# Token-ordered rows with their gate, scatters of slots only, and a new SyncE order, in an adaLN block with routed experts

## The chip, the cores and the metric

One core of one Trainium2 chip. The metric is the device time of one execution in microseconds (us). The kernel before was timed in three runs, and one more execution was profiled.

## The reference

16 batches of 512 tokens of 256 numbers, float32. Cut to what is computed:

```python
mod = (silu(c) @ wmod).reshape(16, 6, 1, -1)
sa, ca, ga, sb, cb, gb = (mod[:, i] for i in range(6))
ga, gb = sign(ga) * max(abs(ga), 0.25), sign(gb) * max(abs(gb), 0.25)
h = layernorm(x) * (1 + ca) + sa
q, k, v = split(h @ Wqkv + bqkv); q, k = q / norm(q), k / norm(k)
x = x + ga * ((q * sum_over_tokens(k * v)) @ Wout + bout)
h = layernorm(x) * (1 + cb) + sb
scores = softmax(h @ router_w); weights, experts = top_k(scores, 2)
for k in (0, 1):      # of 8 experts, each with 1024 places per choice, filled in token order
    ffn += weights[:, k] * scatter_back(gelu(gather(h) @ w1[e]) @ w2[e])
return x + gb * (ffn + bias)
```

## The kernel before, in words

Two stages, one after the other. All float32 products are made of three passes of a split operand (high and low parts).

**Stage 1**, `attend_and_route` (to about 575 us of the span), is a software pipeline over 16 batches. `pipeline` (L225) runs on each engine a list of (function, offset) over steps n from -3 to 17; a function with offset -1 works in step n on batch n-1, so every engine has its own order within a step. VectorE (DVE) takes the statistics of x (L805), later computes x1, the sum after attention (L898, four pieces), the gated Wout (L880, L887), the router's choice (L955 to L991, among them L961 and L984), the four products k*v (L853), the slot numbers (L1014 to L1048), the weights of the choices (L1007) and last h2c (L950). TensorE (PE) makes q, k, v (k and v of a tile end with the bias matmul L622, over 48 rows), the output projection (L673 to L675) and transposes; ScalarE does norms and copies. GpSimd (POOL) has in each step, in this order: `residual` (L367, x1 + gate*bias, stored to `out` by SyncE), `x_gated` (L376, the xg that x1 of the batch after next needs), `shifted` (L384 to L390, h = h2c + shift, with the token number beside it) and `scatter` (L354): eight indirect DMAs that copy rows of 1040 bytes (h, token, gate row, two weights) to their slot in `expert_in`, in DRAM. Slots without a token must hold zeros and the number NOTOK, so 16 stores of 1040 KB clear `expert_in` first.

SyncE (SP) issues the other transfers from a hand-written list. `ahead(n)` (L295): load x of batch n+3 (`xt`, three buffers), load its gate row, store the residual of batch n, load the gates of batch n+3. The gates' load waits for `h2_ready` of batch n+1, that is for `shifted`; the x load of the next `ahead` stands behind it in the queue.

**Stage 2**, `experts`, works through 32 blocks of 512 slots, four per expert. A block is turned by TensorE (`turn_x`, L1229), goes through `hidden(m, q)` and, one block later, `result(m-1, q)`, q from 0 to 3, interleaved: hidden q, then result q. `turn_x(m+1)` stands after hidden(m, 0). SyncE loads block m+2 into `xin` (520 KB). POOL copies the slots' numbers out (L1131, L1132), gathers the gate row of each slot (`gb`, L1141), gathers what `out` holds so far (`so_far`, L1149), and scatters y (L1156) back to `out`; each of them is four indirect DMAs. VectorE makes g_lo (L1296), y (L1307) and y + so_far (L1314), and once per expert the low parts of the next weights (L1286, L1291). The two blocks of one choice of one expert touch different tokens, so `so_far` of an odd block can be read before the scatter of the block ahead of it; that of an even block cannot.

Of the kernel before, what the change touches and what calls it, by code (L numbers as in the profile page):

```python
# [13 lines left out]
P = 128  # L14
# [9 lines left out]
TOK, SEL, W0 = range(3)  # L24
RW = D + 4
# [10 lines left out]
def adaln_moe_kernel(nc, x, Wqkv, bqkv, Wout, bout, router_w, w1, w2, ffn_bias, cond, wmod, out):  # L36
# [5 lines left out]
    expert_in = nc.dram_tensor("expert_in", (E * K * CAP, RW), F32, kind="Internal").ap()  # L42
    in_blocks = expert_in.rearrange("(m p j) d -> m p j d", p=P, j=J)

    with ExitStack() as whole:
# [17 lines left out]
        with ExitStack() as first:  # L63
            sb, ps, sem = tensors(first)
            attend_and_route(nc, sb, ps, sem, x_rows, Wqkv, bqkv, Wout, bout, router_w, ffn_bias, cond, wmod,
                             gates_dram, out_rows, expert_in, ident, w1, w2, w1_raw, w2_raw)
        with ExitStack() as second:
            sb, ps, sem = tensors(second)
            experts(nc, sb, ps, sem, w1, w2, w1_raw, w2_raw, in_blocks, ident, gates_dram, out_flat)


def attend_and_route(nc, sb, ps, sem, x_rows, Wqkv, bqkv, Wout, bout, router_w, ffn_bias, cond, wmod,
                     gates_dram, out_rows, expert_in, ident, w1, w2, w1_raw, w2_raw):
    ZROWS = 8
# [18 lines left out]
    pick_r = sb("pick_r", [P, B], F32R)  # L93
# [13 lines left out]
    zeros = sb("zeros", [P, ZROWS, RW])  # L107
# [37 lines left out]
    h2 = sb("h2", [P, 3, J, RW])  # L145
# [36 lines left out]
    zeros_out, gates_out = map(sem, "zeros_out gates_out".split())  # L182
# [7 lines left out]
      gates_ready wq_hi wq_lo bkv_clear bkv_hi bkv_ready pick_ready zeros_ready rows_mod st1_ready mv1_ready  # L190
# [8 lines left out]
    ZSTORES = ROWS // (P * ZROWS)  # L199

# [7 lines left out]

    def h2_of(m, par):

        return h2[:, 2] if m == B - 1 else h2[:, par]

# [21 lines left out]
    with nc.Block() as block:  # L234
        @block.sync
        def _(sp):
# [25 lines left out]
            def store_zeros(z):  # L262
                per = P * ZROWS
                sp.dma_start(expert_in[z * per:(z + 1) * per, :].rearrange("(p r) d -> p r d", p=P),
                             zeros[:, :, :]).then_inc(zeros_out, 16)
# [15 lines left out]
            sp.wait_ge(s["zeros_ready"], 2)  # L281
            for z in range(0, 5):
                store_zeros(z)
# [7 lines left out]
            for m in (1, 2):  # L291
                load_gates(m)
            for z in range(5, 9):
                store_zeros(z)

            def ahead(n):
                if n + 3 < B:
                    load_x(n + 3)
                    load_bout_gate(n + 3)
                if n < 2:  # L300
                    for z in range(9 + 4 * n, min(13 + 4 * n, ZSTORES)):
                        store_zeros(z)
                store_resid(n, n // 2, n % 2)
                if n + 3 < B:
                    load_gates(n + 3)
# [6 lines left out]
            for n in range(B - 4, B):  # L312
                ahead(n)

            sp.wait_ge(first_w_in, 32)
            for par in (0, 1):
                sp.wait_ge(resid_out[par], 16 * B // 2)

        @block.gpsimd
        def _(pool):  # L320
# [19 lines left out]
            pool.memset(zeros[:, :, :], 0.0).then_inc(s["zeros_ready"], 1)  # L340
            pool.wait_ge(s["zeros_ready"], 1)
            pool.memset(zeros[:, :, D + TOK].bitcast(U32), NOTOK).then_inc(s["zeros_ready"], 1)
# [36 lines left out]

            def shifted(m, i, par):  # L380

                if 1 < m < B - 1:
                    pool.wait_ge(scattered[par], 16 * J * K * i)
# [976 lines left out]
```

## Time and profile before

| | us |
|---|---|
| runs, in rising order | 1334.07, 1342.16, 1344.67 |
| median of the three | 1342.16 |
| the profiled execution | 1350.15 |
| its span in the profile | 1348.1 |
| mean granted TensorE clock | 0.894 |

Busy shares of the span: TensorE 87%, its weight loads 76%, GpSimd 51%, VectorE 48%, ScalarE 42%. These are averages over two stages that differ: what an edit is worth is read from the stage it is in. In timelines, a row that stands for several instructions (x4) gives the start of the first and the time that they take together; the bracket at its end is how long the engine had been idle and what released it. "<- issue" means that the profile shows nothing it waited for. SPq and POOLq are the instruction queues of SyncE and GpSimd. The time at which a matmul ends is modelled, since matmuls overlap: their spacing is read from starts.

### The profile page before, as it was taken

The page shows a single profiled execution, that of the slowest core. Times are in us where ns is not written, and L with a number is a line of the kernel's source. Part 1 is how long each engine was busy: PE and PEld are TensorE (multiplying, and loading weights), DVE is VectorE, ACT ScalarE, POOL GpSimd, SP SyncE. Part 2 cuts the span into 40 slices and gives each one's busy share as a digit, 9 for nine tenths or more (in the row PEclk, how much of TensorE's full clock was granted, in tenths as well). Part 3 has the DMA queues.
Part 4 walks back from the last instruction along what each step waited for, and adds up shares of the span by engine and source line. Part 5 has one row for each costly group of instructions (what it writes and reads, how often), then busy time and mean ns, then how long its engine had stood idle before and what let it go on. Part 6 is the DMA issues. An engine that isn't in the chain of part 4 may idle for free.

```text
span 1348.1 us, 19293 instructions
## 1 busy us (share of the span) xinstructions
PE 1169.4 (87%) x7158; PEld 1024.9 (76%) x7158; DVE 653.4 (48%) x1504; ACT 561.9 (42%) x901; POOL 693.3 (51%) x675
## 2 busy tenths in 40 slices
PE   7867777777777688379999999999999999999996
PEld 4755566656666576369999999999999999999995
DVE  6555555565555366444435344344344354453432
ACT  4444444444444344155334444344344453444331
POOL 1217444444444335662555755665575566557555
PEclk9787877787777779579999999999999999999998
DMA  8743222222222411252324324324234233223212
GB/s 319 315 150 119 87 87 87 87 88 90 87 84 87 143 53 64 90 189 79 109 89 145 113 70 145 107 78 156 79 116 137 91 124 119 89 82 115 75 59 74
DMA packets 53116, 150.94 MB, mean 112 GB/s; under 512 B 11029, under 2 KB 21608, under 8 KB 50976
## 3 DMA queue, kind: packets, MB, share of 16 engines
q1 hardware_dynamic: 28448, 83.10, 17.8%
q0 software_dynamic: 24576, 66.62, 14.3%
q8 instruction: 57, 0.93, 0.3%
q14 instruction: 35, 0.29, 0.1%
HBM read 91.12 MB, written 59.34 MB: 112 GB/s over the span
## 4 chain that ended last, share of the span: by engine, by line
PE 56%; DMA 0%; DVE 0%; issue 0%; ACT 0%; POOL 0%; POOLq 0%
PE ps_y L1257 9%; PE ps_y L1259 9%; PE ps_y L1258 9%; PE ps_h L1243 9%; PE ps_h L1245 9%; PE ps_h L1244 9%; PE ps_x L1229 2%; DMA xin<-expert_in 0%; DVE xT_lo L1281 0%; ACT xT_hi L1186 0%; POOL out_dram L1156 0%; DVE y L1307 0%; DVE y L1314 0%; POOLq L1156 0%
## 5 line engine op out<-in xcount | busy, mean ns | idle before, releaser
L1296 DVE TENSOR_TENSOR g_lo<-g,g_hi 128x1024 fp32r<-128x1024 f32 x128 | 156.9, 1226 | 409.1 <-ACT g_hi L1205 409.1
L1201 ACT ACTIVATE g<-ps_h 128x1024 f32<-128x1024 f32 x128 | 131.2, 1025 | 413.0 <-PE ps_h L1245 413.0
L1257 PE MATMUL ps_y<-w_hi,g_hi 128*128 128x256 f32 x1024 | 291.6, 285 | 0.7 <-issue 0.7
L1259 PE MATMUL ps_y<-w_hi,g_lo 128*128 128x256 f32 x1024 | 288.5, 282 | 0.0
L1258 PE MATMUL ps_y<-w_lo,g_hi 128*128 128x256 f32 x1024 | 287.9, 281 | 0.0
L1156 POOL DMA_INDIRECT out_dram<-y,ids x128 | 136.7, 1068 | 207.6 <-DVE y L1314 173.8
L1243 PE MATMUL ps_h<-xT_hi,w_hi 128*128 128x512 f32 x512 | 203.3, 397 | 2.5 <-DVE xT_lo L1281 2.5
L1245 PE MATMUL ps_h<-xT_hi,w_lo 128*128 128x512 f32 x512 | 202.7, 396 | 0.0
L1244 PE MATMUL ps_h<-xT_lo,w_hi 128*128 128x512 f32 x512 | 202.1, 395 | 0.0
L1257 PEld LDWEIGHTS ps_y<-w_hi,g_hi 128*128 128x128 f32 x1024 | 192.8, 188 | 4.9 <-issue 0.8
L1258 PEld LDWEIGHTS ps_y<-w_lo,g_hi 128*128 128x128 f32 x1024 | 193.1, 189 | 4.3
L1259 PEld LDWEIGHTS ps_y<-w_hi,g_lo 128*128 128x128 f32 x1024 | 192.6, 188 | 0.0
L1149 POOL DMA_INDIRECT so_far<-out_dram,ids x128 | 148.4, 1159 | 62.7 <-issue 34.5
L1141 POOL DMA_INDIRECT gb<-gates_dram,ids x128 | 154.2, 1205 | 38.5 <-issue 33.8
L354 POOL DMA_INDIRECT expert_in<-h,row x128 | 125.4, 980 | 65.6 <-issue 38.5
L390 POOL TENSOR_TENSOR h<-h2c,gates 128x1024 f32<-128x1024 f32 x15 | 35.7, 2377 | 200.7 <-DVE h2c L950 200.7
L1205 ACT ACTIVATE g_hi<-g 128x1024 fp32r<-128x1024 f32 x128 | 135.8, 1061 | 4.1
L684 PE MATMUL ps_T<-ident,x 128*128 128x128 f32 x128 | 30.0, 412 | 119.6 <-DVE x L898 119.2
L684 PEld LDWEIGHTS ps_T<-ident,x 128*128 128x128 f32 x128 | 23.7, 213 | 121.1 <-DVE x L898 121.1
L1245 PEld LDWEIGHTS ps_h<-xT_hi,w_lo 128*128 128x128 f32 x512 | 96.7, 189 | 22.8
L1243 PEld LDWEIGHTS ps_h<-xT_hi,w_hi 128*128 128x128 f32 x512 | 96.9, 189 | 19.9 <-issue 2.8
L1244 PEld LDWEIGHTS ps_h<-xT_lo,w_hi 128*128 128x128 f32 x512 | 97.3, 190 | 17.2
(175 smaller groups left out, 1953.4 us busy)
## 6 DMA issues: line engine op xcount, KB each, us to landing
expert_in<-zeros SPq DMA_DIRECT2D x16, 1040.0 KB, 13.2
xin<-expert_in SPq DMA_DIRECT2D x32, 520.0 KB, 3.6
w_raw<-in_L_ffn_w SPq DMA_DIRECT2D x16, 1024.0 KB, 5.9
gates<-gates_dram SPq DMA_DIRECT2D x16, 640.0 KB, 4.3
xt<-in_L_attn_x SPq DMA_DIRECT2D x16, 512.0 KB, 5.6
out_dram<-resid SPq DMA_DIRECT2D x16, 512.0 KB, 2.7
bout_gate<-gates_dram SPq DMA_DIRECT2D x16, 128.0 KB, 5.5
expert_in<-h,row POOLq DMA_INDIRECT x128, 2.7
```

Source lines behind the costliest of these rows:

```text
L1141: pool.indirect_dma_start(out=gb[:, m % 2, j], out_offset=None, in_=gates_dram, in_offset=index(m, j, SEL)).then_inc(gb_in[m % 2], 16)
L1149: pool.indirect_dma_start(out=so_far[:, m % 2, j], out_offset=None, in_=out_flat, in_offset=index(m, j, TOK), bounds_check=B * T - 1, oob_ ...
L1156: pool.indirect_dma_start(out=out_flat, out_offset=index(m, j, TOK), in_=y[:, m % 2, j], in_offset=None, bounds_check=B * T - 1, oob_is_er ...
L1201: act.activation(g[:, q % 2], ps_h[:, q % 2], ACT.Gelu_apprx_tanh).then_inc(g_ready, 1)
L1205: act.activation(g_hi[:, m % 2, 2 * q:2 * q + 2], g[:, q % 2], ACT.Copy).then_inc(ghi_ready, 1)
L1243: pe.matmul(to, w1_hi[:, w, c, fs], xT_hi[:, par, c], start=(c == 0), stop=False)
L1244: pe.matmul(to, w1_hi[:, w, c, fs], xT_lo[:, par, c], start=False, stop=False)
L1245: last = pe.matmul(to, w1_lo[:, w, c, fs], xT_hi[:, par, c], start=False, stop=(c == C - 1))
L1257: pe.matmul(to, g_hi[:, par, f, rows], w2_hi[:, w, f], start=(f == 0), stop=False)
L1258: pe.matmul(to, g_hi[:, par, f, rows], w2_lo[:, w, f], start=False, stop=False)
L1259: last = pe.matmul(to, g_lo[:, par, f, rows], w2_hi[:, w, f], start=False, stop=(f == FC - 1))
L1296: dve.tensor_tensor(g_lo[:, m % 2, 2 * q:2 * q + 2], g[:, q % 2], g_hi[:, m % 2, 2 * q:2 * q + 2].bitcast(F32), ALU.subtract).then_inc(glo ...
```

## The change

1. **Rows and slots apart.** h goes once per token, in token order, by a plain SyncE DMA (`store_h2`) to `token_rows`, a DRAM tensor of 8193 rows of 2 KB: 256 numbers of h and, beside them, 256 of that batch's gate gb (`store_gb`, DRAM to DRAM). POOL's scatter carries 8 bytes, token and weight, to `slots`. The 16 clearing stores are replaced by one of 128 KB and one of a row for NOTOK.
2. **POOL order in stage 1.** `shifted` stands behind `scatter`; the token numbers have their own stage.
3. **SyncE order.** x and its gate row are loaded for batch n+4, behind the residual of n-1, and the gates behind both.
4. **Bias matmul.** `pick_r` is a full 128 x 128 for each batch, instead of a broadcast column of 48 rows.
5. **Stage 2 gathers its input.** POOL's `gather_rows` (four indirect DMAs of 2-KB rows, three buffers) brings h and gate together; `gb`, `xin` and the two copies go. SyncE loads only slots (16 KB a block). `turn_x(m+1)` moves from behind hidden(m, 0) to behind hidden(m, 2), the split of the next expert's weights from q = 2 to q = 1. `so_far` has one buffer instead of two, so its gather for block m waits for the sums of block m-1. In the last block the adds stand one result later.

```diff
             def scatter(m, i, par):
                 if m == 0:
-                    pool.wait_ge(zeros_out, 16 * ZSTORES)
+                    pool.wait_ge(empty_out, 16)
                 pool.wait_ge(s["ids_ready"], m + 1)
-                pool.wait_ge(s["h2_ready"], m + 1)
...
-                        pool.indirect_dma_start(out=expert_in,
+                        pool.indirect_dma_start(out=slots,
                                                 out_offset=bass.IndirectOffsetOnAxis(ap=at, axis=0),
-                                                in_=h2_of(m, par)[:, j], in_offset=None,
+                                                in_=slot[:, par, j, k], in_offset=None,
...
-            pipeline(pool, [(residual, -1), (x_gated, 1), (shifted, -1), (scatter, -1)])
+            pipeline(pool, [(residual, -1), (x_gated, 1), (tokens, -1), (scatter, -1), (shifted, -1)])
...
             def ahead(n):
...
+                if n > 0:
+                    store_resid(n - 1, (n - 1) // 2, (n - 1) % 2)
+                if n + 4 < B:
+                    load_x(n + 4)
+                    load_bout_gate(n + 4)
+                if n > 0:
+                    store_h2(n - 1)
+                if n + 2 < B:
+                    load_gates(n + 2)
+                if n < B:
+                    store_gb(n)
...
-                    last = pe.matmul(to, pick_r[0:48, m:m + 1].broadcast_to([48, P]), bkv_r[0:48, :],
+                    last = pe.matmul(to, pick_r[:, m], bkv_r[:, :],
                                      start=False, stop=True)
...
+            def gather_rows(m):
+                pool.wait_ge(slot_in[m % DEEP], 16 * (m // DEEP + 1))
+                after(pool, y_ready, J * (m - RDEEP + 1))
+                for j in range(J):
+                    pool.indirect_dma_start(out=rows[:, m % RDEEP, j], out_offset=None, in_=token_rows,
+                                            in_offset=token(m, j)).then_inc(rows_in[m % RDEEP], 16)
...
-                after(pool, sum_ready, J * (m - 1))
...
+                after(pool, sum_ready, J * m)
...
-            for m in range(1, M):
+            for m in range(2, M + 1):
                 if m % NB:
-                    gather_so_far(m)
-                scatter(m - 1)
+                    scatter(m - 2)
                 if m + 1 < M:
-                    meta(m + 1)
+                    gather_rows(m + 1)
+                gather_so_far(m - 1)
                 if m % NB == 0:
-                    gather_so_far(m)
-                if m + 1 < M:
-                    gather_gates(m + 1)
+                    scatter(m - 2)
             scatter(M - 1)
...
                 for q in range(PAIRS):
                     hidden(m, q)
-                    if q == 0 and m + 1 < M:
+                    if q == 2 and m + 1 < M:
                         turn_x(m + 1)
```

SyncE, a step in the middle of stage 1. Before:

```order
L260 DMA out_dram<-resid 128x1024
L250 DMA gates<-gates_dram 128x1280
L245 DMA xt<-in_L_attn_x 128x1024
L255 DMA bout_gate<-gates_dram 128x256
```

Now:

```order
L253 DMA out_dram<-resid 128x1024
L238 DMA xt<-in_L_attn_x 128x1024
L248 DMA bout_gate<-gates_dram 128x256
L257 DMA token_rows<-h 512x1x256
L243 DMA gates<-gates_dram 128x1280
L261 DMA token_rows<-gates_dram 512x256
```

The load of x stands ahead of everything that waits for h, and two stores to `token_rows` have joined the queue.

GpSimd, a step of stage 1. Before (`h` is h2, its add is L390):

```order
L367 TENSOR_TENSOR resid<-x,gates 128x1024
L376 TENSOR_TENSOR xg<-xt,bout_gate 128x1024
L384 IOTA h 128x4
L386 MEMSET h 128x4
L390 TENSOR_TENSOR h<-h2c,gates 128x4x256
L354 DMA expert_in<-h,row 16384x260 x8
```

Now, two steps, so that what follows the scatters is seen:

```order
L368 TENSOR_TENSOR resid<-x,gates 128x1024
L377 TENSOR_TENSOR xg<-xt,bout_gate 128x1024
L384 IOTA slot 128x8
L355 DMA slots<-slot,row 16384x2 x8
L393 TENSOR_TENSOR h<-h2c,gates 128x1024
L368 TENSOR_TENSOR resid<-x,gates 128x1024
L377 TENSOR_TENSOR xg<-xt,bout_gate 128x1024
```

The add of h has moved from ahead of the eight scatters to behind them, next to the two adds of the following step.

GpSimd, two blocks in the middle of stage 2, with its waits. Before (`ids` are the copied slot numbers):

```order
L1156 DMA out_dram<-y,ids 8192x256 [waits sum_ready] x4
L1131 COPY ids<-xin 128x8 [waits y_out1,xin_in1]
L1132 COPY share<-xin 128x8
L1149 DMA so_far<-out_dram,ids 128x256 [waits sum_ready,y_out1]
L1149 DMA so_far<-out_dram,ids 128x256 x3
L1141 DMA gb<-gates_dram,ids 128x256 [waits y_ready,meta_ready]
L1141 DMA gb<-gates_dram,ids 128x256 x3
L1149 DMA so_far<-out_dram,ids 128x256 [waits sum_ready]
L1149 DMA so_far<-out_dram,ids 128x256 x3
L1156 DMA out_dram<-y,ids 8192x256 [waits sum_ready] x4
```

Now (`slot_e` is the block's slots; the eight scatters are those of an even block m, four, and of the odd block behind it, four):

```order
L1159 DMA out_dram<-y,slot_e 8192x256 [waits sum_ready] x8
L1144 DMA rows<-token_rows,slot_e 128x512 [waits y_ready,slot_in2]
L1144 DMA rows<-token_rows,slot_e 128x512 x3
L1152 DMA so_far<-out_dram,slot_e 128x256 [waits sum_ready,y_out1]
L1152 DMA so_far<-out_dram,slot_e 128x256 x3
L1144 DMA rows<-token_rows,slot_e 128x512 [waits y_ready,slot_in3]
L1144 DMA rows<-token_rows,slot_e 128x512 x3
L1152 DMA so_far<-out_dram,slot_e 128x256 [waits sum_ready]
L1152 DMA so_far<-out_dram,slot_e 128x256 x3
```

In an odd block the gather of the next block's rows stands behind four scatters that wait for sums.

## Rows read from the trace of the kernel before

**Rows 1.** Windows view: us busy (count) of each engine, granted clock, DMA

```profile
516.00:520.00 4.00, 3.54 (x8) 2.26 (x9) 1.40 (x4) 0.08 (x1) 0.00 (x0) 0.57 0.00 0
900.00:1000.00 100.00, 100.00 (x652) 90.81 (x651) 43.93 (x61) 43.33 (x41) 62.03 (x61) 1.00 0.34 110
```

**Rows 2.** Waits view, whole span: total us, times, longest; then SyncE's queue

```profile
DVE st L805 <- DMA xt<-in_L_attn_x: 112.4, 13, 16.8
...
PEld ps_kv L622 <- issue: 24.5, 64, 0.7
SPq L250 <- POOL h L390: 246.6, 13, 20.5
```

**Rows 3.** Timeline of VectorE: start, us of row, line, operation, idle before it

```profile
63.19 1.27 DVE L898 SCALAR_TENSOR_TENSOR x<-ps_qo,rq,xg 128x256 f32<-128x256 f32 x3 [3.31 <-PE ps_qo L675]
...
475.58 0.88 DVE L898 SCALAR_TENSOR_TENSOR x<-ps_qo,rq,xg 128x256 f32<-128x256 f32 x2
```

**Rows 4.** Timeline of all engines, stage 1, one step

```profile
323.17 0.38 SPq L245 DMA_DIRECT2D xt<-in_L_attn_x  x1
...
328.69 1.41 DVE L805 BATCH_NORM_STATS2 st<-xt 128x6 f32<-128x256 f32 x4 [8.43 <-DMA xt<-in_L_attn_x]
```

**Rows 5.** Timeline of VectorE, then GpSimd, stage 1, the step without the x wait

```profile
494.27 0.42 DVE L853 TENSOR_TENSOR kv<-ps_kv,k_sb 128x256 f32<-128x256 f32 x1 [0.93 <-ACT k_sb L470]
...
496.44 0.17 DVE L1007 TENSOR_TENSOR h<-shares,h 128x4 f32<-128x4 f32 x1
...
500.57 1.66 DVE L898 SCALAR_TENSOR_TENSOR x<-ps_qo,rq,xg 128x256 f32<-128x256 f32 x4 [2.82 <-PE ps_qo L675]
...
509.73 0.19 DVE L961 TENSOR_TENSOR logits<-scaled_log,rest_log 128x32 f32<-128x32 f32 x1
...
511.14 4.67 DVE L984 TENSOR_TENSOR chosen<-top_no 128x8 f32<-128x8 uint32 x1
...
515.99 0.75 DVE L853 TENSOR_TENSOR kv<-ps_kv,k_sb 128x256 f32<-128x256 f32 x2
...
522.35 0.42 DVE L853 TENSOR_TENSOR kv<-ps_kv,k_sb 128x256 f32<-128x256 f32 x1 [0.93 <-ACT k_sb L470]
...
511.07 2.41 POOL L367 TENSOR_TENSOR resid<-x,gates 128x1024 f32<-128x1024 f32 x1
```

**Rows 6.** Timeline of VectorE, then GpSimd, setup

```profile
33.40 2.44 DVE L768 TENSOR_TENSOR router_cb<-mod_cols,router_sb 128x128 f32<-128x128 f32 x1
...
33.26 4.81 POOL L376 TENSOR_TENSOR xg<-xt,bout_gate 128x1024 f32<-128x1024 f32 x2 [28.42 <-DMA bout_gate<-gates_dram]
```

**Rows 7.** Timeline of TensorE, start of stage 2

```profile
578.94 1.97 PE L1229 MATMUL ps_x<-ident,xin 128*128 128x128 f32 x8 [22.79 <-DMA xin<-expert_in]
```

**Rows 8.** Timeline of TensorE, GpSimd and VectorE, one block of stage 2

```profile
878.80 0.39 PE L1243 MATMUL ps_h<-xT_hi,w_hi 128*128 128x512 f32 x1
...
881.59 1.04 PE L1229 MATMUL ps_x<-ident,xin 128*128 128x128 f32 x8
...
885.31 0.39 PE L1243 MATMUL ps_h<-xT_hi,w_hi 128*128 128x512 f32 x1
...
886.31 0.97 POOL L1156 DMA_INDIRECT out_dram<-y,ids  x1 [0.30 <-issue]
...
898.48 2.56 POOL L1141 DMA_INDIRECT gb<-gates_dram,ids  x1 [0.30 <-issue]
...
897.93 2.29 DVE L1286 TENSOR_TENSOR w_lo<-w_raw,w_hi 128x2048 fp32r<-128x2048 f32 x1 [0.18 <-ACT w_hi L1191]
```

**Rows 9.** DMA view, issues: KB each, median us from issue to landing

```profile
xin<-expert_in SPq DMA_DIRECT2D x32, 520.0 KB, 3.6
...
gb<-gates_dram,ids POOLq DMA_INDIRECT x128, 3.3
```

**Rows 10.** Timeline of VectorE, then GpSimd, last block

```profile
1324.16 1.42 DVE L1314 TENSOR_TENSOR y<-y,so_far 128x256 f32<-128x256 f32 x4
...
1337.36 0.97 POOL L1156 DMA_INDIRECT out_dram<-y,ids  x1 [0.91 <-DVE y L1314]
```

More of the change, by code:

```diff
@@ L23 @@
 ROWS = K * HALF
-TOK, SEL, W0 = range(3)
-RW = D + 4
+TOK, SHARE = range(2)
+MW = 2
 NOTOK = B * T
@@ L280, in _ @@
             load_x(2)
-            sp.wait_ge(s["zeros_ready"], 2)
-            for z in range(0, 5):
-                store_zeros(z)
+            sp.wait_ge(s["empty_ready"], 2)
+            sp.dma_start(slots.rearrange("(p r) w -> p r w", p=P), empty[:, :, :]).then_inc(empty_out, 16)
+            sp.dma_start(token_rows[B * T:B * T + 1, :], no_token[:, :]).then_inc(no_token_out, 16)
             sp.wait_ge(s["gates_ready"], 1)
@@ L290, in _ @@
                 load_bout_gate(m)
[L291 to L294, printed above, removed]
+            load_gates(1)
+            load_x(3)
+            load_bout_gate(3)
             def ahead(n):
[L297 to L305, printed above, removed]
+                if n > 0:
[9 more added lines that the diff above has]
+                    store_gb(n)
             for n in range(B - 4):
@@ L311, in _ @@
             sp.dma_start(w2_raw[:, :, :], w2[0].rearrange("(c p) d -> p c d", p=P)).then_inc(first_w_in, 16)
-            for n in range(B - 4, B):
+            for n in range(B - 4, B + 1):
                 ahead(n)
             sp.wait_ge(first_w_in, 32)
+            sp.wait_ge(no_token_out, 16)
+            sp.wait_ge(gb_out, 16 * B)
             for par in (0, 1):
                 sp.wait_ge(resid_out[par], 16 * B // 2)
+                sp.wait_ge(h2_out[par], 16 * B // 2)
         @block.gpsimd
@@ L1060, in _, with experts @@
                      (-2, setup), (-1, rest_of_setup))
-def experts(nc, sb, ps, sem, w1, w2, w1_raw, w2_raw, in_blocks, ident, gates_dram, out_flat):
-    DEEP = 4
+def experts(nc, sb, ps, sem, w1, w2, w1_raw, w2_raw, token_rows, slots, ident, out_flat):
+    DEEP, RDEEP = 4, 3
     w1_hi = sb("w1_hi", [P, 2, C, F], F32R)
@@ L1068, in experts @@
     w2_lo = sb("w2_lo", [P, 2, FC, D], F32R)
-    xin = sb("xin", [P, 2, J, RW])
-    ids = sb("ids", [P, DEEP, J, 2], U32)
-    share = sb("share", [P, DEEP, J, K])
+    slot = sb("slot_e", [P, DEEP, J, MW])
+    rows = sb("rows", [P, RDEEP, J, 2 * D])
     xT_hi = sb("xT_hi", [P, 2, C, BLK], F32R)
@@ L1076, in experts @@
     g_lo = sb("g_lo", [P, 2, FC, BLK], F32R)
-    gb = sb("gb", [P, 2, J, D])
-    so_far = sb("so_far", [P, 2, J, D])
+    so_far = sb("so_far", [P, J, D])
     y = sb("y", [P, 2, J, D])
@@ L1087, in experts @@
     w1hi_ready, w1lo_ready, w2hi_ready, w2lo_ready = map(sem, "w1hi_ready w1lo_ready w2hi_ready w2lo_ready".split())
-    xin_in = [sem("xin_in0"), sem("xin_in1")]
-    gb_in = [sem("gb_in0"), sem("gb_in1")]
-    so_far_in = [sem("so_far_in0"), sem("so_far_in1")]
+    slot_in = [sem(f"slot_in{t}") for t in range(DEEP)]
+    rows_in = [sem(f"rows_in{t}") for t in range(RDEEP)]
+    so_far_in = sem("so_far_in")
     y_out = [sem("y_out0"), sem("y_out1")]
-    cleared, meta_ready, sum_ready = map(sem, "cleared meta_ready sum_ready".split())
+    cleared, sum_ready = map(sem, "cleared sum_ready".split())
     xT_done, xhi_ready, xlo_ready, h_done, g_ready, ghi_ready, glo_ready, y_done, y_ready = map(
@@ L1119, in _ @@
+            for m in range(DEEP):
+                load_slots(m)
             load_weights(1)
[L1120 to L1121 removed]
+            for m in range(M):
                 if m % PER == 2 and m // PER + 2 < E:
                     load_weights(m // PER + 2)
+                if m + DEEP < M:
+                    load_slots(m + DEEP)
         @block.gpsimd
         def _(pool):
[L1127 to L1132 removed]
@@ L1228, in turn_x @@
                     for c in range(C):
-                        last = pe.transpose(ps_x[:, c, j * P:(j + 1) * P], xin[:, m % 2, j, c * P:(c + 1) * P],
+                        last = pe.transpose(ps_x[:, c, j * P:(j + 1) * P], rows[:, m % RDEEP, j, c * P:(c + 1) * P],
                                             ident[:, :])
@@ L1269, in _ @@
                     hidden(m, q)
-                    if q == 0 and m + 1 < M:
+                    if q == 2 and m + 1 < M:
                         turn_x(m + 1)
@@ L1323, in _ @@
                     g_rest(m, q)
-                    if q == 1 and m + 1 < M:
+                    if q == 2 and m + 1 < M:
                         x_lo(m + 1)
```

152 lines of the change are left out of this document (75 added, 77 removed).

## The prediction

> **What bounds the kernel now.** I read the windows view first, to split the span. In stage 2 TensorE is busy for the whole of a 100-us window, at the full clock [rows 1]: nothing can be gained there without fewer matmuls, and this change takes none away, so stage 2 can only lose. In stage 1 TensorE waits, so I read the waits view for who is late. VectorE's statistics of x wait 112.4 us for the load of x, 13 times, and SyncE's gates load waits 246.6 us for GpSimd's add of h [rows 2]. The timeline joins the two: the load of x is issued at 323.17, right behind that gates load, and the statistics start at 328.69 after 8.43 us of idleness [rows 4]. So the queue order, not the bandwidth, makes VectorE late. What a step costs without it stands in the trace once: x1 of two batches starts at 475.58 and 500.57 [rows 3, 5], with no x wait between: 25.0 us. From 63.19 to 500.57 [rows 3, 5] there are 13 steps in 437.4 us, 33.6 each.
>
> **1. The new SyncE order: the wait goes, and what is late next.** The load of x is now issued behind the residual of the batch before, one step ahead of its use. With the step below, its buffer is free when xg is done, at x1 + 13.8, and it lands some 5.5 later (323.17 to 328.69 [rows 4]), at x1 + 19.4; VectorE reaches the statistics at about x1 + 25. So it is hidden, with 5.6 us to spare. That would take a step to 25.0, if nothing else were late.
>
> But GpSimd's add of h now stands behind the scatters, so three adds run back to back where two did. Place them in the step that began at 500.57 [rows 5]. L1007 ends at 496.61, 3.96 ahead of x1; the first scatter may start some 0.8 later (0.91 of idleness stand before a scatter that VectorE released, [rows 10]). The eight scatters come every 1.27 (0.97 and 0.30 of issue, as the one in [rows 8]): 7 x 1.27 + 0.97 = 9.9. They end at x1 + 6.7, and three adds of 2.4 run to x1 + 13.8. Before, two adds of 2.41 ran from x1 + 10.5 (511.07) to 15.3.
>
> VectorE's router chain arrives in the midst: L961 came at x1 + 9.2 (509.73). The trace shows what then happens: L984, which handles fewer numbers than L961 (0.19), took 4.67, from 511.14 to 515.81, beside the two adds from 511.07 [rows 5]. It was held through both. I take it that L961 is held to the end of the three, x1 + 13.8. From there: the choice and the marks, 2.0 us, to the first k*v (L853) at x1 + 15.8, where it was at x1 + 15.4 in that step (515.99). From the first k*v to the last it took 6.4 (to 522.35), since TensorE has two buffers for k and v and stands still meanwhile. From the last k*v to the next x1 it took 6.3 (494.27 to 500.57). Sum 28.5, less 0.5 for the bias matmul (item 2): a step of **28.0**.
>
> Bounds: 25.0 (held by nothing) and 33.6 (as now). I take 28.0 for eleven steps; the first, with no scatter ahead of its adds, and the last, which was free of the x wait already, at 25.0: 11 x 28.0 + 2 x 25.0 = 358 against 437.4, **-79.4**. The two steps behind 500.57 have no x to wait for; the adds there stand earlier, among other work: **+1**.
>
> A rule of the Trainium skill bears on this: "SBUF — State Buffer", section "SBUF: two separate sides", says that VectorE with two SBUF inputs and a GpSimd instruction that reads SBUF share one port pair, that whichever starts first holds it for its whole instruction, and that the other is blocked. The 4.67 agrees on the block, but by the rule alone the pair could change hands at the end of the first add, and L984 would have run at 513.5. That is rival A below.
>
> **2. The bias matmul.** It is the same number of columns; what may go is the idleness of the weight load ahead of the narrow one, 24.5 us over 64, 0.38 each [rows 2], of which I count 0.25. On the path stand two tiles per step, so 0.5 of the 28.0 above; with nothing saved the sum is 6 worse. Bounds: 0 and 0.8 a step.
>
> **3. Startup.** Sixteen clearing stores of 1040 KB give way to 128 KB. GpSimd's first xg waits to 33.26 for a gate row [rows 6] that itself waits for arithmetic, so most of this was hidden: **-3.5**, bounds 0 and -6, a fifth of the time to 33.26. Against it stand 16 stores of h and 16 of gates to `token_rows` behind the x load; no engine waits for them until stage 1 ends.
>
> **4. Start of stage 2.** The turn started at 578.94, on one DMA [rows 7]. Now slots must land, then four gathers are issued, then the last must land. The slots (16 KB) take about 2 (bounds: none, and the 3.6 of the 520-KB block, [rows 9]), the last gather starts 3.8 later, 1.6 more beside the weights' split (a gather took 2.56 beside one, [rows 8], against 0.97), and lands 3.3 later (gb, [rows 9]). That is 10.7 against the 3.6 of today: **+7**, bounds 5 and 9.
>
> **5. Odd blocks of stage 2.** GpSimd's gather of the next rows stands behind scatter(m-2), which waits for sums. Take the block that starts at 878.80 [rows 8]: the fourth scatter starts at 886.31, so the first gather at about 887.6, which is 8.8 into the block; the fourth at 12.6, beside VectorE's split of g perhaps 12.9; landed 3.3 later [rows 9], at 16.0 to 16.3. TensorE's turn would stand at: 6.5 from hidden 0 to hidden 1 (878.80 to 885.31), less 0.8 for the turn, is 5.7 per q; two of those and one hidden, 2.8 (878.80 to 881.59), is 14.1. So TensorE stands 1.9 to 2.2, and I take 2.15. In six of the fourteen blocks (5, 9, to 25) the split of w1 falls on the gathers, since it has moved to q = 1: 1.6 more (2.56 against 0.97), 3.7. Sum 8 x 2.15 + 6 x 3.7 = **+39.4**. Bounds: 18 (landing at 2.4, no split beside) and 55 (a row of 2 KB lands 1 later than one of 1 KB). In even blocks the gather leads and lands by about 9: nothing.
>
> **6. The clock behind those stalls.** In stage 1 TensorE ran out of free buffers while VectorE was held, and in the window 516 to 520, where it began again, the granted clock was 0.57 [rows 1], that is mostly the lower level of 1.2 GHz: 4 x 0.43 = 1.7 us of work lost. I charge it to the six longer stalls: **+10**; bounds 0 and 14 x 1.7 = 24.
>
> **7. The end.** so_far of the last block has a single buffer, so its gathers now start after the sums at 1325.6 [rows 10] instead of running ahead; then scatter 30 and scatter 31, twelve DMAs in a row: 0.8 + 11 x 1.29 behind 1325.6 puts the last at 1340.6, where it was at 1337.36 [rows 10]: **+3.3**, bounds 0 and 5.
>
> **Sum.** -79.4 + 1 - 3.5 + 7 + 39.4 + 10 + 3.3 = -22.2. The profiled execution took 1350.15 (span 1348.1), so it would take 1328.0. It lies 8.0 above the median of the runs, 1342.16; with the same difference, **1320.0**.
>
> **The rivals.**
> A. *VectorE slips in between the adds.* For it: in the setup a VectorE operation started at 33.40, inside two adds of 4.81 together from 33.26, and was over after 2.44, in the gap between them [rows 6]. Against it: the 4.67. L961 would run when the add in progress ends, at x1 + 9.1 or 11.5, and the step falls to about 25 (TensorE's own 25.0). 11 x 3.0 = 33 less: 1287.
> B. *No stall in stage 2.* The gathers land sooner than 14.1 into the block. Against it: it needs 2 us from nine instructions whose spacing hardly varies. Terms 5 and 6 go: 49 less, 1271. With A, 1238.
> C. *Slower: a gather's issue grows with its row.* GpSimd prepares each indirect DMA; rows of 2 KB have not been seen in this trace, only 1040 and 1024 bytes, at 0.97 to 1.0. If it takes 1.0 more per gather, each odd block stalls 4 more: 14 x 4 = 56, and the time is 1376. It decides from (22.2 + 13.4) / 56 = 0.64 us per gather on for slower by over 1%, from 0.40 for slower at all. For it: bytes double. Against it: nothing in the trace shows GpSimd's time to go with bytes.
> D. *The x load is not early.* Its landing slips by more than the 5.6 us of slack, because it shares queues with two new stores; one that lands 7.6 later, over twice the 5.5 of today, gives a step of 30: 22 more, 1342.
>
> **Chances.** The forecast 0.5, A 0.14, B 0.1 (with A 0.03 of it), C 0.1, D 0.07, the rest small departures. Since I may have missed a wait in a queue that is new, the range runs from 1256 to 1342: down to where A or B holds with a little more, up to D; left out are A with B, and the far end of C. About 1% (13.4 us) is what a measurement of this kernel can tell from no change. Faster by that needs under 1328.7: forecast, A, B, a part of the rest, 0.72. Within it: 0.17. Slower: 0.11, mostly C.
>
> **What would show it.** Right: the statistics of x wait for nothing; L961 or L984 takes some 4 us or more in most steps, and ends with the third add; x1 comes every 28.0; L1229 waits for a gather in odd blocks only, 2.15 and 3.7, and the window behind a long stall has a clock under 1.0; the first turn 7 later in its stage. Wrong: x1 every 25 with short L961 (A), no wait at L1229 (B), gathers of 2 us (C), a wait at the statistics (D), or a wait on `token_rows` stores, of which I expect none.

## The result, and the profile after

The changed kernel takes **1386.94 us** (median of four runs, 1383.17 to 1388.13), against 1342.22 (median of four) for the kernel before: a ratio of 1.035, 95% interval 1.031 to 1.040. It is slower. The forecast was 1320 and faster, with a range up to 1342. The profiled execution took 1388.13, its span is 1386.3, 38.2 more than the 1348.1 of before.

First the page: busy shares, then TensorE's granted clock in 40 slices of the span, then the issues of four of stage 1's transfers, with their median time to landing.

```profile
PE 1165.1 (84%) x7158; PEld 1035.8 (75%) x7158; DVE 696.3 (50%) x1505; ACT 564.9 (41%) x901; POOL 688.5 (50%) x596
...
PEclk9998897888988658999999999999999999999998
...
xt<-in_L_attn_x SPq DMA_DIRECT2D x16, 512.0 KB, 11.0
token_rows<-gates_dram SPq DMA_DIRECT2D x16, 512.0 KB, 12.0
out_dram<-resid SPq DMA_DIRECT2D x16, 512.0 KB, 12.0
...
slots<-slot,row POOLq DMA_INDIRECT x128, 5.6
```

The clock of the kernel before, for comparison:

```profile
PEclk9787877787777779579999999999999999999998
```

The digits look better in stage 1 than before; in stage 2 they read 9 in both, as 9 stands for everything from 0.9 up. The windows view says what that hides, against the 1.00 of [rows 1]:

```profile
900.00:1000.00 100.00, 90.48 (x556) 81.85 (x555) 38.34 (x52) 36.59 (x35) 49.57 (x43) 0.93 0.28 93
```

TensorE, busy for every microsecond of that window before, now stands still for 10 of 100, and its mean granted clock is 7% lower. The waits view names the wait (total, times, longest):

```profile
PE ps_x L1229 <- DMA rows<-token_rows,slot_e: 97.5, 15, 34.5
...
PE ps_kv L620 <- DVE kv L859: 63.6, 15, 6.0
```

The wait for x at the statistics of stage 1, 112.4 us in [rows 2], has fallen to 1.9. Its place has been taken by TensorE's wait for VectorE's products. Five points cut the span into parts: x1 (L904, L898 before) of the first, the fourteenth and the last batch, the first turn (L1229), and the end of TensorE's last matmul. The timeline after, VectorE, then TensorE:

```profile
55.78 0.48 DVE L904 SCALAR_TENSOR_TENSOR x<-ps_qo,rq,xg 128x256 f32<-128x256 f32 x1 [1.76 <-PE ps_qo L678]
...
425.52 0.88 DVE L904 SCALAR_TENSOR_TENSOR x<-ps_qo,rq,xg 128x256 f32<-128x256 f32 x2 [1.18 <-PE ps_qo L678]
...
475.63 0.88 DVE L904 SCALAR_TENSOR_TENSOR x<-ps_qo,rq,xg 128x256 f32<-128x256 f32 x2 [4.34 <-PE ps_qo L678]
...
522.19 1.97 PE L1229 MATMUL ps_x<-ident,rows 128*128 128x128 f32 x8 [34.55 <-DMA rows<-token_rows,slot_e]
...
1372.69 0.28 PE L1259 MATMUL ps_y<-w_hi,g_lo 128*128 128x256 f32 x1
```

The two points of before that were not shown yet:

```profile
544.99 0.48 DVE L898 SCALAR_TENSOR_TENSOR x<-ps_qo,rq,xg 128x256 f32<-128x256 f32 x1 [1.39 <-PE ps_qo L675]
...
1335.30 0.28 PE L1259 MATMUL ps_y<-w_hi,g_lo 128*128 128x256 f32 x1
```

With the other points of before from [rows 3, 5, 7], this gives the account, in us of the span:

| part | before | after | difference | forecast |
|---|---|---|---|---|
| start to the first x1 | 63.2 | 55.8 | -7.4 | -3.5 |
| 13 steps | 437.4 | 369.7 | -67.6 | -79.4 |
| the last two steps | 44.4 | 50.1 | +5.7 | +1 |
| last x1 to the first turn | 33.9 | 46.6 | +12.6 | +7 |
| first turn to the last matmul | 756.6 | 850.8 | +94.1 | +39.4 and +10 |
| behind it | 12.5 | 13.3 | +0.8 | +3.3 |
| sum | 1348.1 | 1386.3 | +38.2 | -22.2 |

Stage 1 gives 67.6 in its steps, stage 2 takes 94.1: the sign turns on one row, the fifth, which the forecast had in its list at half its size.

**A step of stage 1 after**, VectorE, then GpSimd:

```profile
281.18 1.66 DVE L904 SCALAR_TENSOR_TENSOR x<-ps_qo,rq,xg 128x256 f32<-128x256 f32 x4
...
290.31 5.26 DVE L968 TENSOR_TENSOR logits<-scaled_log,rest_log 128x32 f32<-128x32 f32 x1
...
297.14 0.42 DVE L859 TENSOR_TENSOR kv<-ps_kv,k_sb 128x256 f32<-128x256 f32 x1
...
301.42 0.42 DVE L859 TENSOR_TENSOR kv<-ps_kv,k_sb 128x256 f32<-128x256 f32 x1 [1.55 <-ACT k_sb L473]
...
304.39 0.42 DVE L859 TENSOR_TENSOR kv<-ps_kv,k_sb 128x256 f32<-128x256 f32 x1 [1.89 <-ACT k_sb L473]
...
288.47 2.38 POOL L393 TENSOR_TENSOR h<-h2c,gates 128x1024 f32<-128x1024 f32 x1
290.79 2.41 POOL L368 TENSOR_TENSOR resid<-x,gates 128x1024 f32<-128x1024 f32 x1
293.15 2.37 POOL L377 TENSOR_TENSOR xg<-xt,bout_gate 128x1024 f32<-128x1024 f32 x1
```

L968, which is L961 of before, should take 0.19 [rows 5]. It started at 290.31, inside the first of GpSimd's three adds, and ended at 295.57, with the third. Such a hold of 4.7 to 7.3 us stands in 14 of the steps.

**A block of stage 2 after**, GpSimd, VectorE, TensorE:

```profile
869.58 0.97 POOL L1144 DMA_INDIRECT rows<-token_rows,slot_e  x1 [0.31 <-DMA out_dram<-y,slot_e]
870.86 1.44 POOL L1144 DMA_INDIRECT rows<-token_rows,slot_e  x1 [0.31 <-issue]
872.60 2.56 POOL L1144 DMA_INDIRECT rows<-token_rows,slot_e  x1 [0.30 <-issue]
...
872.04 2.29 DVE L1286 TENSOR_TENSOR w_lo<-w_raw,w_hi 128x2048 fp32r<-128x2048 f32 x1 [0.19 <-ACT w_hi L1191]
...
877.47 1.97 PE L1229 MATMUL ps_x<-ident,rows 128*128 128x128 f32 x8 [3.75 <-DMA rows<-token_rows,slot_e]
879.09 0.56 PE L1257 MATMUL ps_y<-w_hi,g_hi 128*128 128x256 f32 x1
879.45 0.41 PE L1258 MATMUL ps_y<-w_lo,g_hi 128*128 128x256 f32 x1
879.66 0.41 PE L1259 MATMUL ps_y<-w_hi,g_lo 128*128 128x256 f32 x1
```

The last gather starts at 872.60, is stretched to 2.56 beside the weights' split, and lands 4.83 after its start; TensorE has stood for 3.75. When it goes on, its matmuls of 256 columns start 0.21 apart (879.45 and 879.66) where those ahead of the stall started 0.12 apart, and the turn takes 1.97, not 1.04 [rows 8]: the lower clock.

### The profile page after: what moved, and what is told of

It reads as the page before. It is cut to its first block, busy times and chain, and to the rows that moved or that the text cites. A ratio compares the mean times of both kernels' runs of the same rounds, so it can differ in the third digit from the quotient of the medians.

```text
span 1386.3 us, 19159 instructions
## 1 busy us (share of the span) xinstructions
PE 1165.1 (84%) x7158; PEld 1035.8 (75%) x7158; DVE 696.3 (50%) x1505; ACT 564.9 (41%) x901; POOL 688.5 (50%) x596
## 4 chain that ended last, share of the span: by engine, by line
PE 39%; DMA 8%; issue 7%; POOL 3%; DVE 3%; ACT 2%; POOLq 0%
PE ps_y L1257 6%; PE ps_y L1258 6%; PE ps_y L1259 6%; PE ps_h L1243 6%; PE ps_h L1245 6%; PE ps_h L1244 6%; DMA rows<-token_rows,slot_e 6%; PE ps_x L1229 3%; POOL out_dram L1159 2%; DMA out_dram<-y,slot_e 2%; DVE y L1313 1%; POOL rows L1144 1%; ACT g L1201 1%; ACT g_hi L1205 1%; DVE g_lo L1296 1%
## 5 line engine op out<-in xcount | busy, mean ns | idle before, releaser
L1257 PE MATMUL ps_y<-w_hi,g_hi 128*128 128x256 f32 x1024 | 300.0, 293 | 0.6 <-issue 0.6
L1144 POOL DMA_INDIRECT rows<-token_rows,slot_e x128 | 149.9, 1171 | 237.5 <-DVE y L1305 189.9
L355 POOL DMA_INDIRECT slots<-slot,row x128 | 134.0, 1047 | 204.1 <-DVE slot L1016 155.3
L1159 POOL DMA_INDIRECT out_dram<-y,slot_e x128 | 146.9, 1148 | 148.1 <-DVE y L1313 113.0
L1257 PEld LDWEIGHTS ps_y<-w_hi,g_hi 128*128 128x128 f32 x1024 | 201.4, 197 | 4.8 <-issue 0.8
L1258 PEld LDWEIGHTS ps_y<-w_lo,g_hi 128*128 128x128 f32 x1024 | 200.9, 196 | 4.4
L1152 POOL DMA_INDIRECT so_far<-out_dram,slot_e x128 | 144.3, 1128 | 51.7 <-issue 39.4
L1229 PE MATMUL ps_x<-ident,rows 128*128 128x128 f32 x256 | 46.7, 343 | 97.5 <-DMA rows<-token_rows,slot_e 97.5
L620 PE MATMUL ps_kv<-wqkv_hi,hT_hi 128*128 128x512 f32 x128 | 65.3, 510 | 63.6 <-DVE kv L859 63.6
L1229 PEld LDWEIGHTS ps_x<-ident,rows 128*128 128x128 f32 x256 | 39.0, 177 | 105.9 <-DMA rows<-token_rows,slot_e 103.7
```

The source lines that it names most:

```text
L1144: pool.indirect_dma_start(out=rows[:, m % RDEEP, j], out_offset=None, in_=token_rows, in_offset=token(m, j)).then_inc(rows_in[m % RDEEP], 16)
L1152: pool.indirect_dma_start(out=so_far[:, j], out_offset=None, in_=out_flat, in_offset=token(m, j), bounds_check=B * T - 1, oob_is_err=False ...
L1159: pool.indirect_dma_start(out=out_flat, out_offset=token(m, j), in_=y[:, m % 2, j], in_offset=None, bounds_check=B * T - 1, oob_is_err=Fal ...
L1257: pe.matmul(to, g_hi[:, par, f, rows], w2_hi[:, w, f], start=(f == 0), stop=False)
L1258: pe.matmul(to, g_hi[:, par, f, rows], w2_lo[:, w, f], start=False, stop=False)
```

## The experiments

Times are medians; each was run beside the kernel before on the same chip, and ratios are to it, with the 95% interval. The kernel before took 1340.0 to 1342.2 in all four groups of runs, so times of different groups can be set side by side.

**1. The gather ahead of the scatter.** Is stage 2's loss the order of two groups of DMAs in odd blocks?

```diff
             for m in range(2, M + 1):
-                if m % NB:
-                    scatter(m - 2)
                 if m + 1 < M:
                     gather_rows(m + 1)
+                if m % NB:
+                    scatter(m - 2)
                 gather_so_far(m - 1)
```

> The changed kernel with one edit: in odd blocks of stage 2 GpSimd gathers the next block's rows ahead of the scatter instead of behind it. Theory S (the stalls of the turn behind the scatter, and the clock lost after them, are the 94 us that stage 2 gained): no wait at the turn in odd blocks, granted clock 1.00, the stage back to 23.4 per block, the time near 1387 - 90 = 1297. Rival R (stage 2 is slower for another reason: rows of 2 KB are slow to gather, weight loads collide with them): the gathers come earlier but still land late where weights are loaded; half of the loss at most goes, 1340 or more.

Measured 1294.94, ratio 0.966 (0.959 to 0.973): 92.0 less than the changed kernel. First turn to last matmul took 760.0 in the profile, against 850.8 and 756.6. The windows view:

```profile
900.00:1000.00 100.00, 100.00 (x650) 90.76 (x649) 42.37 (x57) 42.90 (x41) 58.61 (x53) 1.00 0.37 115
```

Rows of 2 KB, the same weight loads, the same number of gathers, and of the 94.1 lost all but 3.4 is back. Theory S holds; for R those 3.4 are left at most.

**2. The add of h ahead of the scatters.**

```diff
-            pipeline(pool, [(residual, -1), (x_gated, 1), (tokens, -1), (scatter, -1), (shifted, -1)])
+            pipeline(pool, [(residual, -1), (x_gated, 1), (tokens, -1), (shifted, -1), (scatter, -1)])
```

> The changed kernel with GpSimd's add of h back ahead of the scatters, so that two adds stand together instead of three. Theory P (VectorE's small two-input operations are held from their arrival to the end of a run of adds; the run ends at x1 + 13.8 to 14.4 now and would end at x1 + 15.3 with two adds behind later scatters): no gain, step 29 to 30, time 1387 to 1400. Rival Q (it is the third adjacent add that holds VectorE): the step falls by 2.4 or more, 13 steps give 30 us, 1355.

Measured 1349.75, ratio 1.010 (1.000 to 1.020), 37 less than the changed kernel; the 13 steps took 339.2. So the gain is that of Q, and my expectation was wrong. The timeline shows why. A hold is as long as P says: with two adds behind the scatters (299.92 and 302.28), the operation that was caught took

```profile
299.40 5.30 DVE L981 TENSOR_TENSOR spread<-top 128x32 f32<-128x32 f32 x1
...
299.92 2.42 POOL L368 TENSOR_TENSOR resid<-x,gates 128x1024 f32<-128x1024 f32 x1
302.28 2.36 POOL L377 TENSOR_TENSOR xg<-xt,bout_gate 128x1024 f32<-128x1024 f32 x1
```

But only eight steps of the whole stage had one of around 5 us; in three of the 13 steps VectorE's chain had run through before the adds began, in one it met only the second of them (a hold of 2.8), and those four took 21 to 25 where the held ones took 27 to 29. What counts is when the adds begin against the chain, not how many stand together. (The held operation started 0.5 ahead of the first add and was caught all the same.)

**3. The weight loads elsewhere.**

```diff
-                if m % PER == 2 and m // PER + 2 < E:
+                if m % PER == 1 and m // PER + 2 < E:
                     load_weights(m // PER + 2)
```

> The changed kernel with SyncE's load of the next weights one block earlier in its list, so that 2 MB no longer fall on the gathers of blocks 4, 8, 12 and so on. Theory W (these loads make the gathers land after 6.3 to 7.3 us instead of 3.7): the six stalls of 5.3 to 5.9 us fall to about 2.3, 6 x 3.3 = 20 less, and with the shorter stalls some of the clock: 1360 to 1367. Rival (the landing is long because the scatters ahead of the gathers fill the queues): no change, 1387.

Measured 1367.96, ratio 1.021 (1.014 to 1.028): 19.0 less, just short of the range expected. The turn's wait, without the first (35 us, the start of the stage), fell from 63.0 to 44.4, the stage from 850.8 to 831.6. The six long stalls are now 2.4 to 2.6: theory W in sign and size. Only its hope for some of the clock failed. Beyond its stalls the stage lost 94.1 - 63.0 = 31 in the changed kernel and 75.0 - 44.4 = 31 here, so what follows a stall of 2.5 costs as much as what follows one of 5.5. The run also gives the reason for the long stalls of the changed kernel, as at 931.65: the load of w_raw was issued in the midst of the gathers, and the last gather landed 6.6 after its start.

```profile
922.10 0.44 SPq L1115 DMA_DIRECT2D w_raw<-in_L_ffn_w  x1
...
924.98 0.96 POOL L1144 DMA_INDIRECT rows<-token_rows,slot_e  x1 [0.30 <-issue]
...
931.65 1.97 PE L1229 MATMUL ps_x<-ident,rows 128*128 128x128 f32 x8 [5.58 <-DMA rows<-token_rows,slot_e]
```

**4. A wait that makes it faster.** GpSimd's adds are kept back until VectorE has made its marks:

```diff
                 pool.wait_ge(s["h2c_ready"], m + 1)
+                pool.wait_ge(s["onehot_ready"], m + 2)
```

> The changed kernel with one more wait: GpSimd's add of h waits until VectorE has made the onehot marks of the batch after, so the three adds run behind the router's chain instead of into it. Theory P (VectorE is held 5 us by the adds on the path of the step): the 5.3-us operation is gone, the adds start at about x1 + 11.2, the first product follows 3 us sooner, the step falls from 29.0 to 25 to 26, 12 x 3.5 = 42 less, 1345. Rival (TensorE's own work at the low clock sets the step, VectorE's block is beside it): no change or a little slower, since the adds end later, 1387 to 1395.

Measured 1325.90, ratio 0.989 (0.982 to 0.996): 61 less, more than expected. The 13 steps took 314.4; no operation of the router's chain was held. VectorE and GpSimd in one step, whose x1 started at 277.01:

```profile
286.57 0.19 DVE L969 TENSOR_TENSOR logits<-scaled_log,rest_log 128x32 f32<-128x32 f32 x1
...
288.19 0.22 DVE L999 TENSOR_TENSOR onehot<-expert_no,chosen 128x64 bf16<-128x64 f32 x1
...
289.47 0.42 DVE L860 TENSOR_TENSOR kv<-ps_kv,k_sb 128x256 f32<-128x256 f32 x1 [1.06 <-ACT k_sb L474]
...
294.21 0.42 DVE L860 TENSOR_TENSOR kv<-ps_kv,k_sb 128x256 f32<-128x256 f32 x1 [0.55 <-ACT k_sb L474]
...
288.55 2.41 POOL L394 TENSOR_TENSOR h<-h2c,gates 128x1024 f32<-128x1024 f32 x1 [4.33 <-issue]
```

GpSimd idles 4.33 us that it did not idle before, and the step falls from 28.9 to 24. The first product comes at x1 + 12.5, where it came at x1 + 16.0 in the step shown above: the 3.5 that theory P forecast. What was not forecast is that the four products then take 4.7 from the first to the last, where they took 7.2 (297.14 to 304.39): TensorE did not fall to the lower clock, its granted clock from 290 to 294 was 1.00, against 0.50 from 298 to 302 in the changed kernel. The rival, TensorE's work as the bound at 29, is out.

**5. Both edits together** (1 and 4).

> The changed kernel with both edits: gathers ahead of the scatter in odd blocks, and the adds of GpSimd behind VectorE's marks. If the two losses lie in different stages and add up: 1387 - 92 - 61 = 1234. Rival (a faster stage 1 only shifts its queued DMAs into the start of stage 2): the end of stage 1 gives some of it back, 1245 or more.

Measured 1230.22, ratio 0.920 (0.914 to 0.925), 156.7 less than the changed kernel, where 92.0 and 61.0 make 153. They add up. The rival is visible but small, and the total stays under its 1245: from the last x1 to the first turn it took 53.4 instead of 46.6, while the last two steps gained 13.

**6. The bias matmul**, in the kernel with both edits, where TensorE sets more of the step:

```diff
-                    last = pe.matmul(to, pick_r[:, m], bkv_r[:, :],
+                    last = pe.matmul(to, pick_r[0:48, m], bkv_r[0:48, :],
```

> The kernel with both edits, with the bias matmul back to 48 rows. The prediction counted 0.25 us of idleness per tile: with no holds left, TensorE sets more of the step, up to four tiles a step, 13 x 4 x 0.25 = 13 us slower than with both edits at most, 7 as charged (two tiles). Rival (the spacing of the matmuls is the same, and the idleness was none): no difference.

Measured 1231.87 beside 1230.22, ratios 0.921 and 0.920 with wide overlap: no difference where 7 to 13 us were forecast, and the 13 steps of the profiles took 307.0 and 309.4. The weight load's idleness ahead of this matmul is real: 23.8 us over 64 in this run, 2.8 with the full 128 rows. It is worth nothing; that ScalarE and VectorE behind it set the pace of a tile would explain it, but was not tested. Here is the waits line of the run with 48 rows:

```profile
PEld ps_kv L626 <- issue: 23.8, 64, 0.4
```

**7. The gate rows stored at once, and**
**8. slots of 512 bytes**, two answers to why stage 2 starts late.

```diff
             load_bout_gate(3)
+            for n in range(B):
+                store_gb(n)
...
-                if n < B:
-                    store_gb(n)
```

> The kernel with both edits, with the sixteen gate-row stores (DRAM to DRAM, 512 KB each, 12 us to land) issued together before the pipeline instead of one per batch. Theory G (these stores make the DMAs behind them late: x 11 us, residual 12 us, slot scatters 5.6 us): the landings fall back towards 5.6, 2.7 and 2.7, and the wait between the last scatter and the start of stage 2 falls from 11.4 towards 4.3, 7 us less. Rival M (scatters of 8 bytes are slow by themselves): the scatters still drain at one per 1.7 us, no change at the end; the start of the kernel may be some us slower.

```diff
-MW = 2
+MW = 128
...
-                                                in_=slot[:, par, j, k], in_offset=None,
+                                                in_=slot_p[:, par, 2 * (j * K + k):2 * (j * K + k) + MW], in_offset=None,
```

> The kernel with both edits, with a slot of 512 bytes in DRAM: the scatter writes 512 bytes (token, weight and 126 numbers that nobody reads), the clearing is 16 stores of 512 KB. Theory M (writes of 8 bytes are slower than long ones): the scatters land after 2.4 to 2.7 as the 1040-byte ones did, stage 2 starts 4 to 7 us sooner, less a few us of clearing. Rival G (the other stores are in the way): landings stay at 5.6 and up to 10, no gain.

Number 7 measured 1245.19 (ratio 0.929, 0.924 to 0.935): the first step took 47.9, since x and gates queued behind 8 MB. Behind that, landings fell as theory G says (x 5.1, residual 5.8, against 11.0 and 12.0 in the changed kernel), and last x1 to first turn fell from 53.4 to 46.4; but a slot scatter still took 5.7 to land. Number 8 measured 1217.81 (0.910, 0.904 to 0.916), 12.4 less than number 5, all of it between the last x1 and the first turn: 41.6 instead of 53.4. The last scatter of number 8 started at 424.95 and the first load of stage 2 at 430.82, 5.9 later:

```profile
424.95 0.98 POOL L363 DMA_INDIRECT slots<-slot,row  x1 [0.30 <-issue]
...
430.82 2.60 SPq L1133 DMA_DIRECT2D slot_e<-slots  x4
```

In number 5 that distance was 15.5 (427.89 to 443.42), in number 7 11.8, in the changed kernel 11.4. So both are at work, and the short writes are the larger: 9.6 of the 15.5 went with them, 3.7 with the gate-row stores. How long the wide scatters took to land the trace of number 8 does not tell; only this distance does. The Trainium skill, "DMA: Bandwidth & Descriptors", section "Specifications", says that below 512 bytes a transfer is no longer at line rate, because the engine reads, modifies and writes; the runs agree as far as this: scatters of 8 bytes land after 5.6 (up to 10.6), of 1040 bytes after 2.7, and 64 times the bytes made the kernel faster.

**9. The kernel before, with the new SyncE order alone**: x one step ahead, no row, scatter or GpSimd order changed; the loads ahead of the loop move to match.

```diff
...
             def ahead(n):
-                if n + 3 < B:
-                    load_x(n + 3)
-                    load_bout_gate(n + 3)
+                if n > 0:
+                    store_resid(n - 1, (n - 1) // 2, (n - 1) % 2)
+                if n + 4 < B:
+                    load_x(n + 4)
+                    load_bout_gate(n + 4)
...
-                store_resid(n, n // 2, n % 2)
-                if n + 3 < B:
-                    load_gates(n + 3)
+                if n + 2 < B:
+                    load_gates(n + 2)
```

> The kernel before with the new SyncE order alone (x one step earlier, residual of the batch before first, gates of n+2 last); rows, scatters, GpSimd's order and stage 2 as they were. If the x wait of 112 us is what that order removes, and GpSimd's two adds behind the scatters hold VectorE in about half the steps as in the run with the add of h first (13 steps in 339 us against 437): 1341 - 98 = 1243, stage 2 unchanged at 23.4 per block. Rival (the order only works because rows and slots were split, else the scatters' 1040-byte rows and the clearing keep the queues full): the wait at the x statistics stays for the larger part, 1300 or more.

Measured 1259.27, ratio 0.938 (0.932 to 0.945). The x wait is gone, the 13 steps take 360.4, stage 2 is untouched at 757.2. It is 16 over the expectation, as a hold of 4.7 to 5.5 stood in 12 of the steps and not in half of them. In these steps this order alone saves 77.0, more than the 67.6 of the whole change.

**10. The same with GpSimd's adds kept back.**

```diff
                 pool.wait_ge(s["x1_ready"], m + 1)
+                pool.wait_ge(s["onehot_ready"], m + 1)
```

> The same, with GpSimd's residual add waiting until VectorE has made the onehot marks of its batch, so that both adds run behind the router's chain. Theory P: no holds, steps of 23.5 to 24, 13 steps in 306 to 314 us: 1341 - 125 = 1216, and less at the end than the kernels with 8-byte slots. Rival (GpSimd becomes the bound, as the h add must come ahead of eight scatters and then the two adds wait): steps of 26 or more, 1245.

Measured **1211.88**, ratio 0.905 (0.898 to 0.911), the fastest of all; 13 steps in 309.7, last x1 to first turn 33.8. Against number 8 the intervals overlap. So a kernel without the rows in token order is as fast as the best one with them: number 8 is ahead by 3.7 in the 13 steps (306.0) and behind by 7.8 at the start of stage 2 (41.6 against 33.8).

**11. The turn one place later still.**

```diff
-                    if q == 2 and m + 1 < M:
+                    if q == 3 and m + 1 < M:
                         turn_x(m + 1)
```

> The changed kernel with the turn of the next block and its split one place later still, behind hidden(m, 3) instead of hidden(m, 2), that is 19.8 us into the block instead of 14.1. The rows land at most 19.4 to 20 into it, so if the stalls are only a matter of when the turn asks, they go and the time falls towards 1297. Rival (the split of the turned block by ScalarE and VectorE, some 3 us, is then late for the next block's first matmul): every block stalls 1 to 2 us there and the clock falls too, 1340 or more.

Measured 1337.43, ratio 0.998 (0.994 to 1.001), 49.5 less than the changed kernel: the rival, apart from its clock. No turn behind the first waits for a gather any more; the first matmul of the next block waits instead, by 1.09 in about every second block and by 0.93 in the others, since the split of the turned rows comes too late. The row of one block:

```profile
621.12 0.47 PE L1243 MATMUL ps_h<-xT_hi,w_hi 128*128 128x512 f32 x1 [1.09 <-DVE xT_lo L1281]
```

A block takes 24.7 there instead of 23.4, and the stage 800.8. The clock did not fall behind these gaps: the stage spent 14.7 us at the lower level, all of it in its first 30 us, against 88.8 in the changed kernel.

## Why the prediction was wrong

*What bounds the kernel, and item 1.* Right in its mechanism: the x wait went, and the next in line was VectorE, held by three adds from GpSimd's first to its last. The hold was put at x1 + 9.2 to 13.8 and stood, in the step shown, at x1 + 9.1 to 14.4. The size was off by 1 in a step: eleven steps took 29.0 where 28.0 was forecast. The sum has 6.4 from the first product to the last; it was 7.2 (297.14 to 304.39), the last two products (L859) 2.97 apart, since TensorE began again at the lower clock. The last of the 13 steps has its hold too and took 28.2, not 25; the first took 22.4, not 25. Together 11.7 of the 79.4. Experiment 4 confirms the hold as the bound of the step, and rival A is out. Rival D had less to fear than the 5.6 us of slack that the prediction gave it: the landing of x did double, from 5.6 to 11.0, but the x load issued at 295.54 is first read at 336.44, one step later than the prediction had it.

*Item 2, the bias matmul.* Charged with 6 us over the steps, about half of the 11.7; worth nothing in the kernel without holds (experiment 6). In the changed kernel itself it was not tested.

*Item 3.* -7.4 where -3.5 was forecast and -6 was the bound.

*The last two steps and item 4.* The last two steps have a hold each, of 7.0 and 4.7 (from 434.50 and 461.93), which the +1 did not count: +5.7. The stage change was taken apart wrongly. From the first load of stage 2 to the first turn it took 11.1 (511.14 to 522.19) against 4.0, which is the +7 of item 4 (a block's slots are 4 KB, not 16, and took 1.8). Missing was what stands ahead of it: the stage cannot begin before the last slot scatter has landed, and 8-byte scatters land late. From the last scatter to the first load, the kernel before, then the changed one:

```profile
570.60 0.97 POOL L354 DMA_INDIRECT expert_in<-h,row  x1 [0.30 <-issue]
...
574.89 0.80 SPq L1115 DMA_DIRECT2D xin<-expert_in  x2
...
499.75 0.98 POOL L355 DMA_INDIRECT slots<-slot,row  x1 [0.30 <-issue]
...
511.14 1.76 SPq L1124 DMA_DIRECT2D slot_e<-slots  x4
```

That is 11.4 against 4.3, 7.1 more; with the 7 of item 4, less 1.5 as the last scatter now starts sooner after the last x1, it makes the +12.6. I had looked for waits on the new stores of rows and written that nothing waits for them before the stage ends; I did not price that end.

*Item 5, the step that failed.* Of the 60 us between the forecast and the measured span, this item has 24 and the clock behind it 21. The order of waits was right: stalls at the turn in the fourteen odd blocks only. The sum gave eight of 2.15 and six of 3.7. Five of the six came to 3.75 to 3.94 (one to 5.36), and two of the eight, the last ones, with no weight load near, to 2.5 and 2.3, as forecast. The other six were the miss: 5.25 to 5.95 instead of 2.15, as SyncE's load of 2 MB of weights fell on the gathers. The landing time was taken from a median, 3.3 [rows 9], and the range from its neighbourhood, "1 later"; single landings of the same line went up to 6.9 in the trace of before, and I had let the median hide them. The gathers of `gb` before:

```profile
DMA to landing us min/median/max: 2.7/3.3/6.9
```

The gathers of rows in the changed kernel took 3.7 in the median and up to 7.3. The stalls summed to 63.0 where 39.4 was forecast and 55 was the bound.

*Item 6, the clock, failed with it.* Charged to six stalls at 1.7. What the stage lost beyond its stalls is 94.1 - 63.0 = 31, 2.2 for each of fourteen: every stall was followed by the lower clock, also those of 2.3. The bound was 24. The windows behind the two shortest stalls (2.5 at 1252.5, 2.3 at 1303.5):

```profile
1252.50:1256.00 3.50, 3.48 (x17) 3.49 (x18) 1.49 (x2) 1.02 (x1) 2.53 (x3) 0.53 0.27 82
1303.50:1307.00 3.50, 3.46 (x18) 3.46 (x19) 1.81 (x2) 1.02 (x1) 2.69 (x3) 0.56 0.31 91
```

*Item 7.* +0.8 for +3.3: small.

*The range* ended at 1342 for another reason as well. The bounds of items 4, 5 and 6 were each given, but they do not miss apart: 4 and 5 both hang on how late DMAs land when others are in flight, and 6 follows 5; I added the middles and let the range reach only as far as one rival. With the upper bounds of 5 and 6 alone the sum is -22.2 + 16 + 14, and the forecast 1350. Rival C, the slower side, put the price in GpSimd's issue, which hardly grew (median 0.995 for a gather of 2 KB, 0.963 for one of 1 KB). It was slower for a reason that stood in the sum itself.

## What to carry to other kernels

Where one engine is busy all the time at full clock, as in stage 2 here, an edit that makes it wait can be paid twice, in the wait and in the clock behind it, as every stall of 2.3 us or more was here (gaps of 1.1 once in a block left the clock at full); look for the transfer that lands last in its worst place, not at the median. In a queue with waits, put what the busy engine needs ahead of what waits (experiment 1: one swap, 92 us). And an engine with time to spare should do its bulk work when it is in nobody's way, even if that takes one more wait (experiment 4).

## What the runs showed of the hardware that I had not expected

- VectorE's small operation was held through all of GpSimd's back-to-back adds, up to 7.3 us, in 14 of 16 batches; in the setup, by contrast, one was over after 2.44, with the first of two adds [rows 6]. The Trainium skill, "SBUF — State Buffer", section "SBUF: two separate sides", has the exclusive lock for the length of an instruction; the one in the setup agrees, but the holds in the steps are as long as two or three instructions: there the pair did not change hands between.
- Scatters of 8 bytes landed more slowly than GpSimd issued them: the eight from 278.25 on were issued every 1.3 us and landed from 281.3 to 295.9, one per 2.1, the last 8.5 after its start. At the end of stage 1 the last scatter of 8 bytes landed 9.5 after its start, the last one of 1040 bytes, before, 2.4.
- The lower clock stood behind each of the fourteen stalls of the changed kernel, the shortest of them 2.3 us, and cost as much behind stalls of 2.5 as behind those of 5.5 (experiment 3). It stood behind none of the gaps of 1.09 or 0.93 of experiment 11, one in each block.
